# The last attention group by halves of the queries, with part of the closing layers beside it

### What does this kernel compute?

```python
x = x + attn(layernorm(x))     # q, k, v, softmax(q k / sqrt(8) + bias[rel]) v, then @ wo.T
x = x + ffn(layernorm(x))      # wq = ternary(w) per 64 weights
# ffn: gate, up = split(x @ wq_gu.T); h = silu(gate) * up
#      hn = h * rsqrt(mean(h * h) + eps); out = hn @ wq_p.T
```

### What was edited?

For the last group the second pass goes over 2 x 4 steps: all four key tiles for queries 0 to 255, then all four for queries 256 to 511, so that each `shifted`, each exponential and each `values` has half as many columns. The second half's context has its own PSUM bank. The context of token tiles 0 and 1 is copied out, transposed, normalised, transposed back and projected by `wo` between the steps of the second half; tiles 2 and 3 are transposed after the last step, and their back-transposes and projections stand among the first feed-forward blocks, as do their normalisation and their x transposes (at blocks 5 and 6, from 3 and 4). `y` is written over `x_sb`. The last output tile is stored from ScalarE's queue. The last group of quantisation sums comes three steps earlier.

```diff
-LATE_TURNS = (1, 3, 8)
+LATE_TURNS = (1, 3, 5)
...
+    for i in range(2 * T):
+        shifted(NP - 2, i)
+        if i == 0:
+            order.append(("values", NG - 2, T - 1))
+        if i == T:
+            order += [("values", NG - 1, T - 1), ("keep_ctx", 0, 0), ("keep_ctx", 1, 0)]
+        shifted(NP - 1, i)
+        if i == T:
+            order += [("last_T", 0, 0), ("last_T", 1, 0)]
+        elif i == T + 1:
+            order += [("values", NG - 1, T), ("back_T", 0, 0), ("back_T", 1, 0), ("copy_last", 0, 0), ("copy_last", 1, 0)]
+        elif i >= T + 2:
+            order += [("out_project", i - T - 2, 0), ("values", NG - 1, i - 1)]
+        elif i:
+            order.append(("values", NG - 1, i - 1))
+    order += [("values", NG - 1, 2 * T - 1), ("keep_ctx", 2, 0), ("keep_ctx", 3, 0), ("last_T", 2, 0), ("last_T", 3, 0)]
+    return order
...
+    def half_of(u, i):
+
+        if u // 2 < NG - 1:
+            return slice(0, S), i
+        return slice(HALF_S * (i // T), HALF_S * (i // T) + HALF_S), i % T
...
             bank = SHIFT_BANK + 2 * pair
-            nc.scalar.activation(probs[:, kt % 2, 2 * pair:2 * pair + 2, :],
-                                 ps[:, bank:bank + 2, :], ACT.Exp).then_inc(exp_done, 1)
+            nc.scalar.activation(probs[:, turn % 2, 2 * pair:2 * pair + 2, cols],
+                                 ps[:, bank:bank + 2, cols], ACT.Exp).then_inc(exp_done, 1)
...
+        over_last_sums(0)
+        over_last_sums(1)
         dve.wait_ge(ctx_in[1], 16 * 2 * (HALF_G - 1))
...
+        last_over_sums(0)
+        last_over_sums(1)
         moments(0)
         moments(1)
         norm(0)
         norm(1)
+        last_over_sums(2)
+        over_last_sums(2)
+        over_last_sums(3)
+        hidden(0)
+        last_over_sums(3)
+        hidden(1)
         moments(2)
+        hidden(2)
         moments(3)
-        hidden(0)
         norm(2)
-        hidden(1)
+        hidden(3)
         norm(3)
-        hidden(2)
-        for n in range(3, NF):
+        hidden(4)
+        for n in range(5, NF):
             hidden(n)
...
         square(N - 1)
+        store_out(act, T - 1)
...
         pe.wait_ge(d["hat_ready"], STEPS)
-        for t in range(T):
-            last_transpose(t)
-        back_transpose(0)
-        back_transpose(1)
-        project(0)
-        project(1)
-        back_transpose(2)
-        back_transpose(3)
-        project(2)
-        project(3)
         transpose_x(0)
         transpose_x(1)
         gate_up(0)
+        back_transpose(pe, 2)
+        back_transpose(pe, 3)
         gate_up(1)
         down(0)
+        out_project(pe, 2)
         for n in range(2, N):
             gate_up(n)
-            if n in (3, 4):
-                transpose_x(n - 1)
+            if n == 2:
+                out_project(pe, 3)
+            if n in (5, 6):
+                transpose_x(n - 3)
             down(n - 1)
```

More of the change, by code:

```diff
@@ L149, in tensor_order @@
         shifted(u, kt)
-    for g in range(NG):
+    for g in range(NG - 1):
         for kt in range(2 if g == 0 else 0, T):
@@ L155, in tensor_order @@
             shifted(2 * g, kt)
-            early = g == NG - 1 and kt == 0
-            if early:
-                order.append(("values", before // T, before % T))
             shifted(2 * g + 1, kt)
-            if g and not early:
+            if g:
                 order.append(("values", before // T, before % T))
@@ L164, in tensor_order @@
             order.append(("values", 0, T - 2))
-    return order + [("values", NG - 1, T - 1)]
+    for i in range(2 * T):
[15 more added lines that the diff above has]
+    return order
 TENSOR_ORDER = tensor_order()
@@ L690, in attention @@
     V_BANKS = (CTX_BANK, SHIFT_BANK + 1) * 2
+    LAST_CTX = (CTX_BANK, 2)
+    def half_of(u, i):
+        if u // 2 < NG - 1:
+            return slice(0, S), i
+        return slice(HALF_S * (i // T), HALF_S * (i // T) + HALF_S), i % T
     pick_done = sem("pick_done")
@@ L820, in copy_ctx, with keep_ctx @@
             nc.scalar.copy(ctx_sb[:, g % 2, :], ps[:, CTX_BANK, :]).then_inc(ctx_ready, 1)
+        def keep_ctx(t):
+            half = t // 2
+            act.wait_ge(pv_done, T * (NG + half))
+            if t == 0:
+                act.wait_ge(ctx_out[(NG - 1) % 2], 16 * ((NG - 1) // 2))
+            cols = slice(P * t, P * t + P)
+            nc.scalar.copy(ctx_sb[:, (NG - 1) % 2, cols], ps[:, LAST_CTX[half], cols]).then_inc(last_ctx, 1)
         def exponentials(u, kt):
             g, pair = divmod(u, 2)
+            cols, turn = half_of(u, kt)
             act.wait_ge(st_done, NEAR_OF[u, kt] + 1)
@@ L851, in scalar @@
                 d["head"](act, n)
-        act.wait_ge(pv_done, T * NG)
-        act.wait_ge(ctx_out[(NG - 1) % 2], 16 * ((NG - 1) // 2))
-        for t in range(T):
-            cols = slice(P * t, P * t + P)
-            nc.scalar.copy(ctx_sb[:, (NG - 1) % 2, cols], ps[:, CTX_BANK, cols]).then_inc(last_ctx, 1)
+            elif kind == "keep_ctx":
+                keep_ctx(n)
+            elif kind == "copy_last":
+                ff["copy_last"](act, n)
         ff["scalar"](act)
@@ L900, in shifted, with strips @@
                 head = place(u, s)
-                last = nc.tensor.matmul(ps[:, SHIFT_BANK + 2 * pair + s, :], k_op[0:ALL_ROWS, head, P * kt:P * kt + P],
-                                        q_op[0:ALL_ROWS, head, :], start=True, stop=False, skip_group_check=True)
-            if kt == T - 1 and pair == 1:
+                last = nc.tensor.matmul(ps[:, SHIFT_BANK + 2 * pair + s, cols],
+                                        k_op[0:ALL_ROWS, head, P * turn:P * turn + P],
+                                        q_op[0:ALL_ROWS, head, cols], start=True, stop=False, skip_group_check=True)
+            if kt == T - 1 and pair == 1 and g < NG - 1:
                 last.then_inc(qk_used, 1)
+            if not strips(u, kt):
+                last.then_inc(st_done, 1)
+        def strips(u, kt):
+            cols, turn = half_of(u, kt)
+            found = []
+            for j in range(4):
+                lo, hi, off = strip(4 * turn + j)
+                first, end = max(lo, cols.start), min(hi, cols.stop)
+                if first < end:
+                    found.append((j, first, end, off + first - lo))
+            return found
         def near(u, kt):
             for s in range(2):
-                for j in range(4):
-                    lo, hi, off = strip(4 * kt + j)
+                for j, lo, hi, off in strips(u, kt):
                     last = nc.tensor.matmul(ps[32 * j:32 * j + 32, SHIFT_BANK + 2 * (u % 2) + s, lo:hi], hot[:],
@@ L912, in near @@
                                             skip_group_check=True)
-            last.then_inc(st_done, 1)
+            if strips(u, kt):
+                last.then_inc(st_done, 1)
         def pick(n, a):
@@ L949, in values @@
                 pe.wait_ge(ctx_ready, g)
+            cols, turn = half_of(2 * g, kt)
+            bank = LAST_CTX[cols.start // HALF_S]
             for h in range(GH):
-                last = nc.tensor.matmul(ps[32 * h:32 * h + VW, CTX_BANK, :], v_st[:, kt, GH * g + h, :],
-                                        probs[:, kt % 2, h, :], start=(kt == 0), stop=(kt == T - 1),
+                last = nc.tensor.matmul(ps[32 * h:32 * h + VW, bank, cols], v_st[:, turn, GH * g + h, :],
+                                        probs[:, turn % 2, h, cols], start=(turn == 0), stop=(turn == T - 1),
                                         skip_group_check=True)
@@ L964, in tensor @@
         steps = {"tile": scores, "max": lambda u, _: max_T(u), "sum": lambda n, _: quantise["group_sums"](pe, n, bank_of("sum", n, 0)),
-                 "shifted": shifted, "near": near, "values": values, "fill": lambda n, _: fill(), "project_v": project_v, "pick": pick, "project": d["project"]}
+                 "shifted": shifted, "near": near, "values": values, "fill": lambda n, _: fill(), "project_v": project_v, "pick": pick, "project": d["project"],
+                 "last_T": lambda t, _: ff["last_transpose"](pe, t), "back_T": lambda t, _: ff["back_transpose"](pe, t),
+                 "out_project": lambda t, _: ff["out_project"](pe, t), "keep_ctx": lambda t, _: None,
+                 "copy_last": lambda t, _: None}
         for kind, n, i in TENSOR_ORDER:
@@ L975, in tensor @@
                 pe.wait_ge(d["v_copied"], T)
+            if (kind, n) == ("last_T", 0):
+                pe.wait_ge(d["scale_ready"], STEPS)
+                pe.wait_ge(maxr_ready, NP)
             steps[kind](n, i)
@@ L986, in feed_forward @@
     room = probs[:].rearrange("p a h s -> p (a h s)")
-    y = room[:, 0:T * D].rearrange("p (t d) -> p t d", t=T)
+    y = x_sb
     o_sb = room[:, T * D:2 * T * D].rearrange("p (t d) -> p t d", t=T)
@@ L1032, in feed_forward, with place_of, store_out @@
     N = 2 * NF
[L1033 to L1037, removed]
+    GATE, UP_BANK, DOWN = (0, 1), (3, 4), ((5, 6), (2, 7))
+    SUMS = (7, 5)
```

(84 more changed lines are left out.)

### What did one profiled run look like?

How to read it: one execution, slowest core, us unless ns; L and a number is a source line. 1 busy time by engine, 2 the same in 40 slices (tenths; PEclk the granted TensorE clock), 3 DMA queues, 4 the chain that set the end, 5 groups by cost and what they waited for, 6 DMA issues and landing times.

```text
span 198.7 us, 3963 instructions; the slowest of 8 cores (195.6 to 198.7 us)
## 1 busy us (share of the span) xinstructions
PE 184.8 (93%) x1394; PEld 78.9 (40%) x1394; DVE 148.6 (75%) x397; ACT 110.9 (56%) x179; POOL 101.5 (51%) x168
## 2 busy tenths in 40 slices
PE   5997999889999999999999999998998888999992
PEld 1443563221323323223323223232221557888881
DVE  5499889973997999999999998999127689223222
ACT  2126542322567767866876876876986424533340
POOL 4368030110312076996997978699985024342441
PEclk9999999957999999999999999999999799999998
DMA  6611503824813503503603504112020000000101
GB/s 137 165 22 40 166 34 64 153 78 140 222 69 106 181 26 117 174 19 86 206 17 87 208 15 160 33 53 75 11 72 10 0 0 2 3 0 25 33 0 53
DMA packets 8865, 15.21 MB, mean 77 GB/s; under 512 B 1396, under 2 KB 5405, under 8 KB 8845
## 3 DMA queue, kind: packets, MB, share of 16 engines
q1 hardware_dynamic: 6205, 9.94, 17.0%
q0 software_dynamic: 944, 3.41, 5.2%
q10 hardware_dynamic: 1696, 1.60, 4.1%
HBM read 10.06 MB, written 3.74 MB: 69 GB/s over the span
## 4 chain that ended last, share of the span: by engine, by line
PE 66%; DVE 16%; POOL 4%; DMA 4%; issue 3%; ACT 3%; POOLq 0%; ACTq 0%; DVEq 0%
PE ps L951 12%; PE ps L881 12%; PE ps L901 12%; PE ps L1261 7%; DVE ps L776 7%; PE ps L910 6%; PE ps L1274 6%; DMA x_sb<-in_x 3%; PE ps L930 2%; PE ps L1239 2%; PE ps L649 2%; ACT probs L829 1%; PE ps L942 1%; PE ps L886 1%; DMA q_op<-max_rows 1%
## 5 line engine op out<-in xcount | busy, mean ns | idle before, releaser
L776 DVE CUSTOM_DVE_ANT_0 ps<-ps,toep 128x512 f32<-128x512 f32 x128 | 85.4, 715 | 10.4 <-PE ps L881 10.0
L829 ACT ACTIVATE probs<-ps 128x1024 f32<-128x1024 f32 x64 | 64.6, 1019 | 36.5 <-PE ps L910 35.9
L881 PE MATMUL ps<-k_op,q_op 72*128 72x512 bf16 x128 | 48.5, 391 | 1.1 <-DVE row_max L776 1.0
L901 PE MATMUL ps<-q_op,k_op 123*128 123x512 bf16 x128 | 39.0, 386 | 0.6 <-DMA q_op<-max_rows 0.5
L951 PE MATMUL ps<-probs,v_st 128*16 128x512 f32 x256 | 34.7, 607 | 0.4 <-ACT probs L829 0.4
L881 PEld LDWEIGHTS ps<-k_op,q_op 72*128 72x128 bf16 x128 | 12.2, 97 | 40.8 <-DVE row_max L776 28.8
L741 POOL CAST max_parts<-row_max 128x8 bf16<-128x8 f32 x16 | 3.0, 187 | 48.7 <-DVE row_max L776 48.7
L910 PE MATMUL ps<-near_t,hot 96*32 96x160 bf16 (+2 forms) x512 | 20.8, 235 | 0.0
L1135 DVE TENSOR_TENSOR probs<-probs,ps 128x256 f32<-128x256 f32 x16 | 6.7, 420 | 15.3 <-PE ps L1261 13.7
L776 DVE DVE_READ_ACCUMULATOR2_ANT row_max<- 128x1 f32 x128 | 17.9, 140 | 0.0
L910 PEld LDWEIGHTS ps<-near_t,hot 96*32 96x32 bf16 x512 | 7.8, 94 | 24.2 <-issue 24.2
(11 more groups left out here) (119 smaller groups left out, 229.7 us busy)
## 6 DMA issues: line engine op xcount, KB each, us to landing
w_raw<-in_w_gu POOLq DMA_DIRECT2D x4, 512.0 KB, 6.1
q_op<-parts_scr SPq DMA_DIRECT2D x21, 96.0 KB
k_op<-parts_scr SPq DMA_DIRECT2D x21, 96.0 KB
ctx_scr<-ctx_sb SPq DMA_DIRECT2D x7, 256.0 KB, 2.0
parts_scr<-split SPq DMA_DIRECT2D x3, 384.0 KB, 4.8
w_raw<-in_w_p POOLq DMA_DIRECT2D x2, 512.0 KB, 5.5
wqk<-in_wqk_t SPq DMA_DIRECT2D x1, 512.0 KB, 7.3
k_op<-key_row ACTq DMA_DIRECT2D x1, 512.0 KB, 5.0
```

The source lines that it names most:

```text
L776: nc.vector.tensor_tensor_reduce(out=ps[:, bank, :], in0=ps[:, bank, :], in1=toep[:, P * qt:P * qt + S][:, ::-1], scale=1.0, scalar=-3.0e3 ...
L829: nc.scalar.activation(probs[:, kt % 2, 2 * pair:2 * pair + 2, :], ps[:, bank:bank + 2, :], ACT.Exp).then_inc(exp_done, 1)
L881: nc.tensor.matmul(ps[:, bank_of("tile", u, i), :], q_op[0:QK_ROWS, head, P * qt:P * qt + P], k_op[0:QK_ROWS, head, :], start=True, stop=T ...
L901: last = nc.tensor.matmul(ps[:, SHIFT_BANK + 2 * pair + s, :], k_op[0:ALL_ROWS, head, P * kt:P * kt + P], q_op[0:ALL_ROWS, head, :], start ...
```

### What were the times without the change?

| | before |
|---|---|
| time, median of 3 runs | 201.6 us (200.92 to 202.3) |
| time of the profiled execution | 200.57 us |
| span of its slowest core | 198.7 us |
| TensorE busy (PE) | 184.8 us, 93% |
| VectorE busy (DVE) | 148.6 us, 75% |
| ScalarE busy (ACT) | 110.9 us, 56% |
| GpSimd busy (POOL) | 101.5 us, 51% |
| share of the chain that ended last | PE 66%, DVE 16%, POOL 4%, DMA 4% |

### What happened to the run time?

Slower: a run takes 2.1% more time than it did.

The kernel became slower: 204.92 us (median of 6 runs, 204.43 to 207.45) against 201.13 us of the kernel before in the same sessions. The ratio is 1.0214, with a 95% interval of 1.0146 to 1.0281, so 2.9 to 5.7 us. (All ratios here leave out runs that were disturbed, which medians may contain.)

The account below looks back on a forecast made before the run. TensorE was taken to bound both sides of the changed place. Terms of -3.2 (earlier first gate block), +2.5 (work paid later) and -0.4 us (last store) gave about -1.1 us, hence 200.5 us, range 198.2 to 203.0.

Parts of the forecast that it names:

- earlier first gate block: Start of the feed-forward layer: first gate block near 161.6 us instead of 164.76 us, 3.2 us earlier.
- work paid later: Among the feed-forward blocks: projections and back-transposes of tiles 2 and 3, no longer hidden, cost 1.97 + 0.5 = 2.5 us.
- last store: End of the kernel: storing the last output on a second queue gives perhaps 0.4 us.
- so no net change: Before the first gate block: TensorE nearly idle some 4 us, low clock again costing about 1.7 us as before.
- The longer group: Last group: ends about 4 us later, near 157.7 us instead of 153.63 us.
- The work put into it: Inside the last group: two of four projections, about 2.0 us at full clock, and two of each transpose, about 0.7 us.
- near strips: Last group: about a quarter more of these strips, some 0.7 us.
- waits: Last group: more waiting since each exponential is half as long, put at 1 us.
- the way to slower that was named: Half steps: exponential-to-scores round adds about 0.4 us in each of eight, near 203.7 us; slower by over 1% 0.23.
- From the second projection to the first gate block: Residual, moments, norm, transposes and copy on VectorE and ScalarE: chain as before, 4.75 us.

### Why was the prediction wrong?

The prediction was 200.5 us with a range of 198.2 to 203.0, by a sum of -3.2 us (earlier first gate block) + 2.5 us (work paid later) - 0.4 us (last store), with nothing for the low clock. The kernel took 204.92 us against 201.13. The main cause: the move itself earns almost nothing. The closing part gains 3.4 us by lying beside the last group (9.79 - 3.69 = 6.10 us less behind it, 2.69 us more in it), and the first half of the feed-forward layer pays 3.15 us of that back. What is left is the price of the halved steps, 2.0 us, and of the low clock, at least 1.3 us. From the trace, on most cores: 0.2 + 2.0 - 3.4 + 3.15 + 1.3 = 3.2 us; the 0.2 us lie just ahead of the group, where the last product for the quantisation sums now stands. In the prediction's own terms: the first gate block is 1.2 us earlier and not 3.2, 3.15 us are paid later and not 2.5, the low clock adds 1.3 us and not nothing, and the last store gives nothing. Point by point:

- **The low clock was counted wrongly, the largest miss.** The prediction expected the low clock again and wrote "so no net change". But its 3.2 us were measured from the first gate block (the first products of the feed-forward layer) of a core that had just paid for the low clock; the earlier start thus already held the saving of that cost, and the clock then fell again at the new place. The same cost had to be added once more. At the new place it is 19.49 to 20.8 us in the first half of the feed-forward layer, 1.3 us, and more on some cores; at the old place, between the last values step and the first gate block, it was 11.13 - 9.79 = 1.34 us, and not the 1.7 us of the prediction. Besides, the core read was not typical: in the profiled executions 2 of 8 cores had the low clock in the closing part before the change and 7 of 8 after it. With eleven products of zeros put on TensorE in the thin stretch ahead of the first block the clock stayed at 1.00 on all eight cores and the ratio to the kernel before went from 1.021 to 1.012. After the change TensorE is busy for 1.22 of the 3.69 us between the last values step and the first block; before, projections stood on it until 2.35 us ahead of that block. What decides is not shown: in the last 2 us ahead of the block TensorE was busy for only 0.56 us before the change and the clock stayed at 1.00, and after it for 0.68 us on the core without the low clock as on those with it. The Trainium skill, "TensorE: Matmul & The Clock Gate", section "What's actually happening", calls the slow state the default, from which activity releases the engine; this trace agrees (0.75 of 2 us busy, then 0.57 as the mean of 4 us).
- **The longer group was seen, at 4 us instead of 4.7.** Its terms as they stand add up to 4.4 us, and 4 was taken. The work put into it was right: 2.7 us predicted, 14.58 - 11.89 = 2.69 us measured. Cutting the steps was put at 0.7 us of near strips and 1 us of waits; with the last group halved and nothing of the closing part put into it the group took 11.89 us instead of 9.85, so 2.04 us. The size is near, but the waits did not come: TensorE's idle time in the group was 0.74 us before and 0.70 us in that run, and its busy time rose by 2.08 us, as a product of half the columns costs more than half. So the way to slower that was named, a round from exponential to scores and back at about 0.4 us more in each of the eight steps, is not what the runs show; the steps cost about 0.25 us more each, on TensorE.
- **From the second projection to the first gate block** 4.75 us were predicted; 159.07 + 1.13 to 164.89 is 4.69 us. That chain was read rightly. At equal clock the first gate block starts 18.27 us after the copy of group 6's context instead of 19.64, so 1.4 us earlier (1.2 with the 0.2 us that now lie ahead of that copy), and not 3.2. Of the missing 2.0 us 1.3 are the low clock of the core that was read, and about 0.7 the longer group.
- **What is paid later was named rightly and sized too small:** 2.5 us, measured 19.49 - 16.34 = 3.15 us. It was taken for TensorE's work alone. By the profile TensorE's busy time in this stretch rose by 18.94 - 16.34 = 2.60 us, near the prediction, and 0.55 us are idle time that was not foreseen, in which it waits for VectorE. With the projections of the third and fourth token tile, which now stand among the first blocks, cut to almost nothing only 0.91 us came back, because VectorE was behind as well. The normalisation of these two tiles moved there too; GpSimd, whose order puts their roots ahead of its sums of squares, then added three squares in a row beside VectorE's last normalisation, whose three operations took 2.58 us instead of 1.21, and TensorE waited. With the projections still cut, adding two squares earlier gave back another 1.00 us; with them in place this was not run. Moving VectorE's divisions forward gave nothing. Of the remaining 17.56 - 16.34 = 1.2 us the back-transposes fill 0.5 to 0.6; the rest was not taken apart, and the later x transposes were not tried.
- **The last store on a second queue** was put at 0.4 us. From the last output on VectorE to the end of the span it is 2.2 to 2.5 us before and after: nothing.

Open is the difference between the 3.2 to 3.5 us of the stages and the 3.8 us between the medians; the interval of 2.9 to 5.7 us holds both. The time is that of the slowest of eight cores, and the untouched part before the last group varied by up to 4 us between cores (group 5's context was copied at 132.2 to 136.2 us in the profiled execution).

### What carries over to other kernels?

Work that stood in a gap costs nothing there; before it is moved, ask which engine is free at its new place, on all the engines that it uses, and count only what is not paid again. A cost that sits inside the stretch one measures from (here the low clock) must not be called "unchanged" if it moves out of the stretch: add it at its new place. And read a stage on all cores before taking one core's value for the kernel's.

### What did the runs show of the hardware that was not expected?

- Eleven products of zeros, 128x512 each, in the stretch of 3.7 us ahead of the first gate block kept the granted clock at 1.00 on all eight cores, and delayed the first gate block by nothing that can be seen (18.28 us after the copy of group 6's context, 18.27 without them on a core at full clock).
- VectorE beside GpSimd's additions: a subtract of two tiles in SBUF took 0.97 us instead of 0.43, a cast 0.83 instead of 0.29, a scale and shift 0.78 instead of 0.41, alike within 0.01 us on all eight cores. With two of the additions moved earlier, so that only the end of one lay beside the first of the three, they took 0.43, 0.29 and 0.49 us. The Trainium skill, "SBUF — State Buffer", section "Who interferes with whom", says that a VectorE instruction with two SBUF inputs contends with GpSimd instructions that read SBUF, and that copies, casts and tensor-scalar operations can contend with GpSimd in some modes; this trace agrees for the subtract, and for the other two as far as they grew longer, since the trace does not show their mode.
- A step of half the columns keeps much of the cost of a whole one: 0.60 us instead of 1.02 for the exponential, 277 ns instead of 384 for a scores product, and 2.04 us more for the group of eight steps.
